# Linear attention with k and q one group ahead, and gathers of expert rows without the empty slots

## The diff under test

- Keys and queries of group g+1 are projected, their maxima and exponentials taken and the queries scaled while the context of group g is made; the keys are turned at the end of the group before. Values are projected apart.
- The copy of the turned keys moves from VectorE to ScalarE. The scaling by 1/C and by DH0 ** -0.5 are folded into neighbouring operations. The layer norm's two multiplications become four fused operations of 128x64, and its bias is added to x beforehand by GpSimd.
- VectorE's order in a group changes; both low splits of the expert weights come after the mix.
- In the routed stage the index of an empty slot is now out of bounds, so that its row is not fetched; the buffer of gathered rows is cleared once ahead.

```diff
-                    def group(g, first=False, last_group=False):
+                    def group(g, square_of=None, last_group=False):
                         act.wait_ge(k_max, g + 1)
                         for b in range(2):
                             nc.scalar.activation(k_exp[:, b, 0:N], kp[:, b, :], ACT.Exp, scale=UNSCALE,
@@ -586,24 +586,28 @@
                         act.wait_ge(q_shifted, g + 1)
                         nc.scalar.activation(q_tok[:, :, :, :], q_tok[:, :, :, :], ACT.Exp,
                                              scale=UNSCALE).then_inc(q_exped, 1)
-                        act.wait_ge(qv_ps, g + 1)
+                        if square_of is not None:
+                            square(square_of)
+                        act.wait_ge(values_ps, g + 1)
                         nc.scalar.activation(v_tok[:, :, :], v_ps, ACT.Copy, scale=UNSCALE).then_inc(v_copied, 1)
                         if not last_group:
                             nc.scalar.copy(x_grp[:, :], x16[:, bass.ds((g + 1) * GTOK, GTOK)]).then_inc(x_copied, 1)
                         split_high(g, 0)
                         act.wait_ge(kt_ps, g + 1)
                         nc.scalar.copy(kt_mem[:, :, :], ps[0:MEM, 4, 0:2 * HID0].rearrange(
-                            "p (b d) -> p b d", b=2)).then_inc(ktm_copied, 1)
-                        if not first:
-                            square(g - 1)
+                            "p (b d) -> p b d", b=2)).then_inc(kt_copied, 1)
+                        nc.scalar.copy(kt[:, :, :], ps[:, 3, :].rearrange(
+                            "p (t d) -> p t d", t=TPG)).then_inc(kt_copied, 1)
                         act.wait_ge(qt_ps, g + 1)
                         nc.scalar.copy(q_ch[:, :], ps[:, 7, :]).then_inc(qt_copied, 1)
                         split_high(g, 1)
 
-                    group(0, first=True)
-                    with act.Fori(1, GROUPS - 1) as g:
-                        group(g)
-                    group(GROUPS - 1, last_group=True)
+                    group(0)
+                    group(1)
+                    with act.Fori(2, GROUPS - 1) as g:
+                        group(g, square_of=g - 2)
+                    group(GROUPS - 1, square_of=GROUPS - 3, last_group=True)
+                    square(GROUPS - 2)
...
-                    def queries_values(tiles):
-                        for t in tiles:
-                            for w in range(2):
-                                for part in range(2):
-                                    last = nc.tensor.matmul(qv[:, w, t, :], x_grp[:, t * P:(t + 1) * P],
-                                                            qvk16[:, part, w * HID0:(w + 1) * HID0],
-                                                            start=(part == 0), stop=(part == 1))
+                    def project(w):
+                        for t in range(TPG):
+                            for part in range(2):
+                                last = nc.tensor.matmul(qv[:, w, t, :], x_grp[:, t * P:(t + 1) * P],
+                                                        qvk16[:, part, w * HID0:(w + 1) * HID0],
+                                                        start=(part == 0), stop=(part == 1))
                         return last
 
-                    def group(g, last_group=False):
+                    def turn_keys(g):
                         pe.wait_ge(k_exped, g + 1)
                         for b in range(2):
                             for j in range(2):
@@ -639,6 +642,8 @@
                             last = nc.tensor.transpose(ps[0:MEM, 4, b * P:(b + 1) * P],
                                                        k_exp[:, b, N:], idn[:, :])
                         last.then_inc(kt_ps, 1)
+
+                    def group(g, last_group=False):
                         pe.wait_ge(q_ready, g + 1)
                         for t in range(TPG):
                             last = nc.tensor.transpose(ps[:, 7, t * P:(t + 1) * P],
@@ -646,9 +651,9 @@
                         last.then_inc(qt_ps, 1)
                         if not last_group:
                             keys(g + 1)
+                            project(0).then_inc(queries_ps, 1)
                         pe.wait_ge(v_copied, g + 1)
-                        pe.wait_ge(kt_copied, g + 1)
-                        pe.wait_ge(ktm_copied, g + 1)
+                        pe.wait_ge(kt_copied, g * 2 + 2)
                         for b in range(2):
                             o = ps[:, 5, b * P:(b + 1) * P]
                             for j in range(2):
@@ -657,14 +662,14 @@
                             last = nc.tensor.matmul(o, v_mem[:, :], kt_mem[:, b, :], start=False, stop=True)
                         last.then_inc(ctx_ps, 1)
                         if not last_group:
-                            queries_values((0, 1))
+                            project(1).then_inc(values_ps, 1)
                         pe.wait_ge(ctx_ready, g + 1)
                         for b in range(2):
                             last = nc.tensor.matmul(ps[:, 6, b * C:(b + 1) * C], ctx_t[:, b, :], out_w[:, :],
                                                     start=True, stop=True)
                         last.then_inc(mix_ps, 1)
                         if not last_group:
-                            queries_values((2, 3)).then_inc(qv_ps, 1)
+                            turn_keys(g + 1)
                         pe.wait_ge(mix_ready, g + 1)
                         pe.wait_ge(qt_copied, g + 1)
                         for t in range(TPG):
@@ -675,13 +680,19 @@
 
                     pe.wait_ge(qvk_low, 1)
                     keys(0)
-                    queries_values(range(TPG)).then_inc(qv_ps, 1)
+                    project(0).then_inc(queries_ps, 1)
+                    project(1).then_inc(values_ps, 1)
+                    turn_keys(0)
...
+                    pool.wait_ge(loaded["l0"], want["l0"])
+                    nc.gpsimd.tensor_tensor(x_tok[:, :, :], x_tok[:, :, :],
+                                            ln_rows[:, 2, :].unsqueeze(1).broadcast_to((P, NT, C)),
+                                            ALU.add).then_inc(x_biased, 1)
...
-                        c.link(nc.vector.tensor_scalar(y_st[:, 0, :], y_st[:, 0, :], 1.0 / C, None, ALU.mult))
-                        nc.vector.tensor_tensor(y, y, wide4(y_st[:, 0, :]), ALU.add).then_inc(y_sq_in, 1)
+                        nc.vector.scalar_tensor_tensor(y, wide4(y_st[:, 0, :]), 1.0 / C, y, ALU.mult,
+                                                       ALU.add).then_inc(y_sq_in, 1)
 
...
-                        c.link(nc.vector.tensor_tensor(y, y, wide4(y_st[:, 3, :]), ALU.mult))
-                        c.link(nc.vector.tensor_tensor(y, y, rows(1), ALU.mult))
-                        c.link(nc.vector.tensor_tensor(y, y, rows(2), ALU.add))
+                        for t in range(TPG):
+                            last = nc.vector.scalar_tensor_tensor(y[:, t, :], y[:, t, :], y_st[:, 3, t:t + 1],
+                                                                  ln_rows[:, 1, :], ALU.mult, ALU.mult)
+                        c.link(last)
                         xg = x_tok[:, bass.ds(g * TPG, TPG), :]
                         c.link(nc.vector.tensor_tensor(xg, xg, y, ALU.add))
 
@@ -735,57 +747,73 @@
                                                        w16[:, 0, bass.ds(col, CHUNK0)], ALU.mult,
                                                        ALU.subtract).then_inc(w_split, 1)
 
-                    def group(g, first=False):
+                    def maxima(g):
                         dve.wait_ge(k_ps, g + 1)
-
                         c.link(nc.vector.tensor_reduce(nk_max[:, :, 0], kp, AX.X, ALU.max, negate=True))
                         nc.vector.scalar_tensor_tensor(nk_max[:, :, 1], nk_max[:, :, 0], UNSCALE,
                                                        nk_mem[:, :].broadcast_to((HID0, 2)),
                                                        ALU.mult, ALU.min).then_inc(k_max, 1)
-                        dve.wait_ge(qv_ps, g + 1)
-
+                        dve.wait_ge(queries_ps, g + 1)
                         c.link(nc.vector.tensor_reduce(q_st[:, 0, :, :], q_ps, AX.X, ALU.max))
                         nc.vector.tensor_tensor(q_tok[:, :, :, :], q_ps,
                                                 q_st[:, 0, :, :].unsqueeze(3).broadcast_to((P, TPG, HEADS0, DH0)),
                                                 ALU.subtract).then_inc(q_shifted, 1)
-                        if not first:
-                            centre(g - 1)
+
+                    def query_sums(g):
                         dve.wait_ge(q_exped, g + 1)
                         c.link(nc.vector.tensor_reduce(q_st[:, 0, :, :], q_tok[:, :, :, :], AX.X, ALU.add))
+
+                    def query_ready(g):
                         c.link(nc.vector.reciprocal(q_st[:, 1, :, :], q_st[:, 0, :, :]))
```

(58 more changed lines are left out.)

## What the kernel has to compute

```python
def _L0_conv_ref(x, memory, W_qkv, W_out, b_out, ln_g, ln_b):
    x_ext = concatenate([x.reshape(b, c, n), memory], axis=2)    # n = 256, 16 memory columns
    q, k, v = split(einsum('oc,bcn->bon', W_qkv, x_ext), 3, axis=1)   # 8 heads of 16
    q = softmax(to_heads(q), axis=2) * DIM_HEAD ** -0.5
    k = softmax(to_heads(k), axis=3)
    context = einsum('bhdn,bhen->bhde', k, v)
    out = einsum('bhde,bhdn->bhen', context, q)
    y = einsum('oc,bcn->bon', W_out, out) + b_out
    return (y - mean(y)) / sqrt(var(y) + EPS) * ln_g + ln_b

def _L0_ffn_ref(x, router_w, w1, w2, w3):
    gates = ...                                    # softmax, the best 2 of 8, normalised
    h = silu(x @ w1[e]) * (x @ w3[e])              # hidden width 682
    return sum over e of gates[:, e] * (h @ w2[e])

x = x + _L0_conv_ref(_ln_c(x), ...)
t = t + _L0_ffn_ref(_ln_t(t), ...)
```

## Baseline

| what | us |
|---|---|
| median of three executions (1231.57 to 1236.25) | 1232.04 |
| the profiled execution | 1233.88, span 1232.0 |
| 45 to 148 us (linear attention): TensorE busy, VectorE busy, ScalarE busy | 80.06, 83.31, 39.39 of 103 |
| granted TensorE clock in that stretch | 0.53 |
| end of the last VectorE operation of linear attention | 146.7 |
| 225 to 462 us (expert blocks): TensorE, VectorE, ScalarE, GpSimd busy | 193.78, 74.27, 74.06, 139.01 of 237 |
| granted clock there | 0.92 |
| first gather on GpSimd; TensorE's only wait that ended on a gather | 217.6; 9.6 |
| VectorE in one group: key maxima, query maxima and shift | 0.69, 0.16; 0.68, 0.69 |
| bias and centring of y (four operations) | 0.41, 0.42, 0.17, 0.43 |
| query sums, reciprocal, scaling | 0.68, 0.35, 0.69 |
| copy of the turned keys; key inverse (three operations) | 0.68; 0.15, 0.17, 0.17 |
| variance (two); low splits (two) | 0.42, 0.17; 0.94, 0.88 |
| finish (four operations) | 0.42, 0.42, 0.42, 0.43 |
| context mask; mix scaling (two of 128x64) | 0.42; 0.48 |

### Profiler output for the unedited kernel

How to read it: one execution, slowest core, us unless ns; L and a number is a source line. 1 busy time by engine, 2 the same in 40 slices (tenths; PEclk the granted TensorE clock), 3 DMA queues, 4 the chain that set the end, 5 groups by cost and what they waited for, 6 DMA issues and landing times. The chain is left out here.

```text
span 1232.0 us, 21857 instructions
## 1 busy us (share of the span) xinstructions
PE 925.7 (75%) x6760; PEld 602.1 (49%) x6760; DVE 742.7 (60%) x1939; ACT 629.9 (51%) x1286; POOL 275.2 (22%) x304
## 2 busy tenths in 40 slices
PE   4787426587889889075889895899685999967297
PEld 1676312476778779064666663343352333324142
DVE  6688779233333234576888887777597344445654
ACT  4444210133333334366888884678583777746153
POOL 2000110655656553232000001011231000015100
PEclk9556555699988899575999997899796999988689
DMA  3221160011000110200101110000100000000000
GB/s 113 62 59 48 31 108 0 20 20 19 18 17 19 20 17 13 80 23 21 53 35 51 51 44 18 1 1 0 53 1 1 1 0 0 0 10 11 1 0 34
DMA packets 25265, 33.05 MB, mean 27 GB/s; under 512 B 11376, under 2 KB 14422, under 8 KB 24814
## 3 DMA queue, kind: packets, MB, share of 16 engines
q1 hardware_dynamic: 20206, 27.50, 7.7%
q0 software_dynamic: 4992, 4.67, 1.9%
HBM read 19.31 MB, written 4.91 MB: 20 GB/s over the span
## 5 line engine op out<-in xcount | busy, mean ns | idle before, releaser
L1673 DVE SCALAR_TENSOR_TENSOR routed_hid_stage<-ps,routed_act_stage 128x512 f32<-128x512 f32 (+1 forms) x117 | 70.4, 602 | 182.2 <-ACT routed_act_stage L1457 161.8
L1746 PE MATMUL ps<-routed_x_stage,w_sb 128*128 128x256 f16 x858 | 126.9, 290 | 40.5 <-ACT routed_x_stage L1465 30.5
L1044 ACT ACTIVATE hid_stage<-ps,b_col_sb 128x512 f32<-128x512 f32 x192 | 122.9, 684 | 46.8 <-PE ps L985 46.7
L1457 ACT ACTIVATE routed_act_stage<-ps 128x512 f32<-128x512 f32 x117 | 70.3, 601 | 136.8 <-PE ps L1746 113.0
L1756 PE MATMUL ps<-w_sb,routed_hid_stage 128*128 x936 | 127.9, 282 | 3.4 <-issue 3.4
L1756 PEld LDWEIGHTS ps<-w_sb,routed_hid_stage 128*128 128x128 f32 x936 | 121.6, 202 | 6.2 <-issue 3.8
L1746 PEld LDWEIGHTS ps<-routed_x_stage,w_sb 128*128 x858 | 87.1, 106 | 60.1 <-issue 44.3
L985 PE MATMUL ps<-x_sb,w_sb 128*128 (+1 forms) x384 | 103.6, 388 | 6.1 <-ACT hid_stage L1044 6.1
L1002 PE MATMUL ps<-hid_stage,w_sb 128*64 128x512 f32 x384 | 105.2, 627 | 0.0
L1518 POOL DMA_INDIRECT expert_out<-routed_rows_stage,give_stage x78 | 78.2, 1003 | 95.3 <-ACT routed_rows_stage L1472 80.7
L1510 POOL DMA_INDIRECT routed_got_stage<-expert_rows,take_stage x78 | 80.4, 1031 | 81.4 <-DVE give_stage L1650 57.9
(11 more groups left out here) (382 smaller groups left out, 1879.2 us busy)
## 6 DMA issues: line engine op xcount, KB each, us to landing
w_stage_sb<-f_w SPq DMA_DIRECT2D x32, 176.0 KB, 3.1
x_sb<-w_sb SPq DMA_DIRECT2D x16, 256.0 KB, 2.4
rt_sb<-vals_stage SPq DMA_DIRECT2D x16, 256.0 KB, 2.3
rel_bias_sb<-bias_bands SPq DMA_DIRECT2D x16, 128.0 KB
w_stage_sb<-f_w SPq DMA_DIRECT2D x14, 128.0 KB, 3.0
w_sb<-f_w SPq DMA_DIRECT2D x1, 1536.0 KB
routed_got_stage<-expert_rows,take_stage POOLq DMA_INDIRECT x78
expert_out<-routed_rows_stage,give_stage POOLq DMA_INDIRECT x78
```

The costliest lines, as they stand in the source:

```text
L1044: nc.scalar.activation(hid[:, n % RING, :], ps[:, n % H_BANKS, :], func, bias=b1_col[:, b:b + 1], scale=UNSCALE).then_inc(h_act, 1)
L1457: nc.scalar.activation(act_h[:, n, :], ps[:, H1 + (q + n) % 2, :], ACT.Silu, scale=UNSCALE).then_inc(h_act, 1)
L1673: last = nc.vector.scalar_tensor_tensor(hid[:, q % 2, n, 0:full], ps[:, H3 + (q + n) % 2, 0:full], UNSCALE, act_h[:, n, 0:full], ALU.mult, ...
L1746: last = nc.tensor.matmul(o, w16[:, part, bass.ds(col, P)], xb[:, q % 2, :], start=(part == 0), stop=(part == 1))
```

## Measured

Change in run time: +1.1%.

The changed kernel took 1248.19 us (median of 10, 1240.59 to 1249.92) against 1231.9 us for the kernel before (10, 1229.55 to 1239.05): a ratio of 1.0114, interval 1.009 to 1.0139, so 14 us slower (11 to 17).

What follows compares the result with a forecast made beforehand. VectorE nearly bounds linear attention before; after, a weight-load cycle of 13.1 us plus some 0.7 was taken as a 13.5 us period, ending the stage at 150.3 against 146.7, +3.6 us: 1235 us predicted, between 1224 and 1242.

Steps and rivals of the forecast that it cites:

- The mechanism of the period: Linear attention: late second low split starts its load late; in-order ScalarE waits, delaying the exponentials VectorE's sums await; period 13.5 us.
- The period was taken at 13.5 us: Distance between linear attention groups after the change, against 12.84 us before; VectorE idles about 2.4 us in it.
- 13.1 for the cycle: Linear attention group: load wait and ScalarE's split and exponentials, 6.0 us, then VectorE's sums through second split, with gaps 0.4.
- 0.7 for TensorE's late results: Linear attention: some 0.7 us more per group where TensorE at half clock delivers the context and the mix late.
- The term that was too small: Linear attention: the next weight load lands 3.1 us after the low split frees its staging half.
- The other parts of that cycle: ScalarE's split 0.8, key exponentials 1.5, query exponential 0.6 us; then VectorE's operations from sums 0.7 to split 0.9, gaps 0.4.
- VectorE was to start group 1 at 52.4: Start of linear attention: VectorE's start of group 1, estimated from the operations' durations, at 52.4 us.
- The stage was to end at 150.3: Linear attention: six periods and a last group with layer norm, 16.9, end at 150.3 against 146.7 us: +3.6.
- the skipped rows gain nothing and the gathers start no earlier: Routed stage: hardly an empty slot in the block TensorE waited for; gathers no earlier apart from one small operation less, -0.2 us.
- the clear of the gather buffer runs on an idle GpSimd: Routed stage: clearing the buffer of gathered rows runs on an idle GpSimd; no time was given for it.
- The way to the other side: Linear attention: ScalarE's load wait is absorbed, period 10.7 us, stage ends at 133.5, 13 us sooner: 1219 us; faster 0.22.
- The chances: Whole kernel against the one before: 0.22 faster, 0.48 within 0.5%, 0.30 slower.

## Looking back

### Why the prediction missed

1235 us was predicted, within 1224 to 1242, and 1248.2 was measured, 14 us slower than before by the ratio. The mechanism of the period was right and mis-sized; a second cost was given no price; and about half of the miss lay behind linear attention, where the prediction put nothing.

The main cause of the measured time is the cycle through the weight loads, and it is shown. The expert weights come in chunks through a staging buffer with two halves. ScalarE splits off the high half of each chunk, VectorE the low one, and only when the low split is done may the next load into that half of the buffer start. The prediction said that the low splits, put late in VectorE's group, start these loads late, so that ScalarE, in order, waits for a load ahead of the exponentials that VectorE needs. In the changed kernel ScalarE waits 51.7 us for these loads, VectorE 21.6 us for the query exponential, and a group takes 14.0 us against 12.8 before. With the low splits put earlier in VectorE's order, and nothing else, a group took 11.4 us and the kernel 1224.4, at the same granted clock (0.64 from 90 to 126 us in both); with ScalarE's high splits moved behind the exponentials and the copies instead, 10.9 us and 1221.1. So the pipelining and the shorter VectorE work are worth 7 to 11 us against the kernel before, and these waits ate that and more.

- The period was taken at 13.5 us: VectorE's own six groups, from 53.4 (group 1) to 137.9 (group 7), took 14.1 us each, 3.5 us more in all. The prediction's own terms, 13.1 for the cycle and 0.7 for TensorE's late results, add up to 13.8; it took 0.3 less without a reason. The term that was too small is the load: 3.1 us was the median from issue to landing of one transfer, but a chunk is two transfers, and from the end of the second low split to ScalarE's use of the chunk it was 3.7 (95.86 to 99.58). The other parts of that cycle were 2.8 us on ScalarE, where 2.9 were expected, and 7.4 on VectorE, where 7.1 were; of these 7.4, VectorE waited 0.22 for TensorE and not 0.7.
- VectorE was to start group 1 at 52.4: it was 53.4. Two errors nearly cancel in it, which is luck. GpSimd's addition of the norm bias to x was given no price; it held up VectorE's low split of the projection weights, 4.40 us instead of 0.56, and with it the first key maxima by 3.4 us (39.2 against 35.8). The estimate of the stretch from there to group 1 was 2.4 us too long. Without GpSimd's operation the split took 0.56 us again, and the lowest and the highest times were 3.5 and 3.8 us lower; at the end of the stage the trace shows only 0.8 us of it. The Trainium skill, SBUF — State Buffer, "Who interferes with whom", says that a VectorE instruction with two SBUF inputs contends with a GpSimd instruction that reads SBUF, that the pair of ports they share is an exclusive lock, and that the order of issue decides who blocks. The trace agrees: VectorE's operation began 0.51 us after GpSimd's and ended 0.41 us after it.
- The stage was to end at 150.3: it ended at 155.6, by 1.0 us from the start, 3.5 from the periods and 0.8 from the last group with its norm, 17.7 and not 16.9.
- That the skipped rows gain nothing and the gathers start no earlier was right. With the gather change alone the kernel took 1233.8 us, a ratio of 1.0012 (0.9992 to 1.0033), and a gather took GpSimd 1.02 us as before.
- That the clear of the gather buffer runs on an idle GpSimd is true of GpSimd, but it was not free for VectorE: a scaling of 128x16 took 0.54 us behind it and 0.17 before. It is too small to show in the time.
- About half of the miss stands in one more step. The sum ended with linear attention, as if a stage that ends 8.9 us later moved the end by 8.9 us. The kernel lost 14 us by the ratio, so some 5 arose in stages of unchanged code. In the pair of traces it was 4.0: 8.9 us behind at the first gather and 12.9 at the last update of x. One of these stages, the similarity stage, took 44.8 us against 41.2 at a granted clock of 0.84 against 0.91, and 2.0 us came back behind it. With 8.8 us of VectorE work that changes no result added to the old kernel at the end of linear attention it took 12 us more, between 9 and 15. So such a loss also occurs without the change; why it does is open.
- The way to the other side, that ScalarE's wait is absorbed, periods fall to 10.7 us and the time to 1219, did not happen in this kernel; with both high splits moved it nearly did, at 10.9 us and 1221.1.

The chances gave 0.30 to slower by over 0.5%. With the errors inside the stage alone, 5.3 us at its end, the forecast would have been 1240, slower by 0.7% and still within its range; what put the time outside it is the loss behind the stage.

### What to carry to other kernels

When work is reordered around a double buffer, follow what frees each half: an operation off the critical path (here a low split of weights) sets when the next load starts, and an in-order engine that must wait for that load holds up everything behind it. Put the consumer that frees the buffer early, or the operation that waits for the load behind the ones that others need; against the changed kernel the one gave 24 us here and the other 27. When one stage is changed, do not carry its gain or loss to the end one for one: leave some us of the range for the stages behind it. An idle engine is not free of charge: look at what GpSimd overlaps on VectorE, above all at the start of a stage where one small VectorE operation is all that TensorE waits for.

### What the hardware showed beyond what was expected

A VectorE operation of 128x384 with two inputs from SBUF took 4.40 us instead of 0.56 beside a GpSimd addition of 4.50 us over 128x2048, and 0.56 again with the addition left out; nothing in VectorE's own rows tells that it was blocked, since the time counts as busy. The start of the routed stage shows what is held up and what is not:

```profile
156.12 1.80 POOL L1522 MEMSET routed_got_stage<- 128x2048 f16 x1 [1.87 <-POOLq L540]
156.17 1.22 DVE L1570 TENSOR_REDUCE st_sb<-x_tok_sb 128x16 f32<-128x1024 f32 x1 [0.55 <-PEq L540]
...
157.42 0.54 DVE L1571 TENSOR_SCALAR st_sb<-st_sb 128x16 f32<-128x16 f32 x1
```

The reduction ran beside the clear at its usual 1.22 us, as before the change (1.22), and the small scaling, which took 0.17 before, ended 0.04 us after the clear did (157.96 and 157.92). In the old kernel with the clear and the index change alone it took 0.54 us too, so the clear is what held it up. The Trainium skill, SBUF — State Buffer, "Who interferes with whom", has a reduction never contend on this chip, and a scaling able to contend in the modes that use both ports; this trace agrees with the first and fits the second.

VectorE work of 8.8 us that changes no result, added at the end of one stage, made the kernel 12 us longer, between 9 and 15. A later stage of unchanged code ran at a granted clock of 0.84 in 43.7 to 44.8 us in some traces, and at 0.91 in 41.2 us in others; why is not settled by these runs.
